# Expert tiles in bodies of two, with rings of two buffers

## What was changed

The rings of tokens, weights, activations and results shrink from four buffers to two, the body from four tiles to two, and gathers run four tiles ahead where they ran six. The loop covers bodies 2 to I - 3, with two bodies unrolled at each end, where I is now half the number of tiles. ScalarE's order changes: within a step it copies the weights of tile n + 2 first, then the tokens of n + 3, then activates n + 2; before, it copied the tokens of n + 3, activated n + 2 and copied the weights of n + 4 last. The waits that guard a buffer are written with RT and RX, so `activate(n + 2)` now waits for `down_proj(n)` (before, for `down_proj(n - 2)`), and `copy_w(n + 2)` waits for `up_proj(n)` (as `copy_w(n + 4)` did).

```diff
-    RX, RT, AHEAD = 4, 4, 6
+    RX, RT, AHEAD = 2, 2, 4
     I = N // RX
...
             body(0)
-            with eng.Fori(1, I - 1) as i:
+            body(1)
+            with eng.Fori(2, I - 2) as i:
                 body(i)
-            body(I - 1, end=True)
+            body(I - 2)
+            body(I - 1)
+
+        def exists(n):
+            return not isinstance(n, int) or n < N
...
@@ tensor
-                def body(i, end=False):
+                def body(i):
                     for u in range(RX):
                         n = RX * i + u
                         e = expert_of(n)
-                        if not end or u + 2 < RX:
+                        if exists(n + 2):
                             up_proj(n + 2, u + 2)
-                        if not end or u + 3 < RX:
+                        if exists(n + 3):
                             turn_x(n + 3, u + 3, i + (u + 3) // RX)
                         down_proj(n, u, e)
...
@@ scalar
-                        if not end or u + 3 < RX:
+                        if exists(n + 2):
+                            copy_w(n + 2, u + 2)
+                        if exists(n + 3):
                             copy_x(n + 3, u + 3)
-                        if not end or u + 2 < RX:
+                        if exists(n + 2):
                             activate(n + 2, u + 2)
-                        if not end or u + 4 < RX:
-                            copy_w(n + 4, u + 4)
                 copy_w(0, 0)
                 copy_x(0, 0)
                 copy_w(1, 1)
                 copy_x(1, 1)
                 activate(0, 0)
-                copy_w(2, 2)
                 copy_x(2, 2)
                 activate(1, 1)
-                copy_w(3, 3)
                 groups(act, body)
```

More of the change, by code:

```diff
@@ L861, in _ @@
                 up_proj(0, 0)
-                turn_x(2, 2, 0)
+                turn_x(2, 0, 1)
                 up_proj(1, 1)
@@ L923, in body @@
                         n = RX * i + u
-                        if m.b1 is not None and (not end or u + 2 < RX):
+                        if m.b1 is not None and exists(n + 2):
                             es.append(expert_of(n + 2))
```

## What the kernel has to compute

```python
h = gelu(einsum('td,edh->teh', flat, W1))            # layer 0: top 1, no biases
h = gelu(einsum('bsd,edh->bseh', x, w1) + b1)        # layer 1: top 2, biases b1 and b2
h = relu(xf @ W1[e] + b1[e]); y = h @ W2[e] + b2[e]  # layer 3: top 2, biases b1 and b2
```

## Where the time went without the edit

| | before |
|---|---|
| median of 3 runs | 1865.11 us (1859.33 to 1867.15) |
| profiled execution | 1856.92 us, span 1854.9 us |
| granted TensorE clock, mean of the span | 0.838 |
| TensorE matmul busy | 1258.0 us (68%) |
| VectorE busy | 906.8 us (49%) |
| GpSimd busy | 826.1 us (45%) |
| ScalarE busy | 574.6 us (31%) |
| `up_proj` matmuls, line 838 | 1472, 211.4 us, 288 ns mean |
| `down_proj` matmuls, line 846 | 1472, 202.5 us, 281 ns mean |
| `copy_w`, line 872 | 184, 113.7 us, 618 ns mean |
| `activate` with bias, line 887 | 144, 90.8 us, 630 ns mean |

### One profiled run, no edit

The page is one execution under the profiler, slowest core; times in us unless marked ns, Lnnn a source line. Parts: engine busy times, 40 slices in busy tenths (PEclk is TensorE's granted clock), DMA queues, the critical chain, the costliest instruction groups (busy, mean ns, idle before and its releaser), DMA issues. The chain is left out here.

```text
span 1854.9 us, 31409 instructions
## 1 busy us (share of the span) xinstructions
PE 1258.0 (68%) x8737; PEld 1013.3 (55%) x8739; DVE 906.8 (49%) x2263; ACT 574.6 (31%) x1090; POOL 826.1 (45%) x915
## 2 busy tenths in 40 slices
PE   4375855466665238888165758999579998678881
PEld 1365755356665228777154434655347874367771
DVE  3243114355555763333765784533358883633334
ACT  3013521111112106554132322222144454145550
POOL 4114754233332117777111436888554431067771
PEclk9557985688888559999587988999889999689996
DMA  3004123311110041111400313555400000411115
GB/s 101 8 24 140 51 71 67 57 36 37 34 35 23 0 151 49 51 51 51 105 1 9 86 46 70 113 96 111 88 9 1 0 0 7 148 41 52 51 51 146
DMA packets 132690, 105.10 MB, mean 57 GB/s; under 512 B 26506, under 2 KB 114954, under 8 KB 132490
## 3 DMA queue, kind: packets, MB, share of 16 engines
q1 hardware_dynamic: 99042, 63.91, 12.9%
q0 software_dynamic: 23040, 33.06, 8.0%
q10 hardware_dynamic: 10544, 7.34, 1.3%
HBM read 74.64 MB, written 29.62 MB: 56 GB/s over the span
## 5 line engine op out<-in xcount | busy, mean ns | idle before, releaser
L838 PE MATMUL psum<-f_xsT,f_w1e 128*128 128x128 f32 x1472 | 211.4, 288 | 52.7 <-issue 27.2
L805 POOL DMA_INDIRECT f_xs<-d_xn,f_src x184 | 178.2, 969 | 139.2 <-SPq L801 84.1
L838 PEld LDWEIGHTS psum<-f_xsT,f_w1e 128*128 128x128 f32 x1472 | 183.3, 196 | 77.3 <-issue 41.1
L809 POOL DMA_INDIRECT d_y<-f_y,f_dst x184 | 181.5, 986 | 63.3 <-issue 52.8
L846 PE MATMUL psum<-f_w,f_hT 128*128 x1472 | 202.5, 281 | 0.0
L917 DVE TENSOR_TENSOR f_hpre<-psum,f_b 128x512 f32<-128x512 f32 x144 | 99.6, 691 | 196.8 <-PE psum L838 112.9
L846 PEld LDWEIGHTS psum<-f_w,f_hT 128*128 128x128 f32 x1472 | 178.3, 192 | 5.8 <-issue 0.2
L365 PE MATMUL psum<-ident,xn 128*128 128x128 f32 x256 | 47.5, 360 | 186.1 <-DVE xn L338 186.1
L365 PEld LDWEIGHTS psum<-ident,xn 128*128 128x128 f32 x256 | 40.0, 188 | 192.8 <-ACT xn L379 187.2
L872 ACT COPY f_w1e<-f_w 128x512 f32 x184 | 113.7, 618 | 91.2 <-PEq L1389 56.4
L1249 PE MATMUL psum<-a_vb,a_pt 128*128 (+1 forms) x512 | 84.5, 333 | 84.0 <-DVE a_pt L1271 84.0
(11 more groups left out here) (428 smaller groups left out, 2647.4 us busy)
## 6 DMA issues: line engine op xcount, KB each, us to landing
a_mb<-d_m SPq DMA_DIRECT2D x128, 64.0 KB, 2.5
d_xn<-xn SPq DMA_DIRECT2D x3, 2048.0 KB, 9.4
f_yback<-d_y SPq DMA_DIRECT2D x10, 512.0 KB, 5.2
f_yback<-d_y ACTq DMA_DIRECT2D x10, 512.0 KB, 6.0
f_w<-in_L_ffn_W SPq DMA_DIRECT2D x2, 2048.0 KB, 15.6
a_v<-in_ctx SPq DMA_DIRECT2D x4, 1024.0 KB, 10.9
f_wg<-in_WgT SPq DMA_DIRECT2D x16, 256.0 KB, 2.8
f_wu<-in_WuT SPq DMA_DIRECT2D x16, 256.0 KB, 3.1
```

The source lines that it names most:

```text
L805: nc.gpsimd.indirect_dma_start(xs[:, u % RX, :], None, k.d_xn, bass.IndirectOffsetOnAxis(m.src[:, n:n + 1], 0)).then_inc(gathered[u % RX], 16)
L809: nc.gpsimd.indirect_dma_start(k.d_y, bass.IndirectOffsetOnAxis(m.dst[:, n:n + 1], 0), y[:, u % RT, :], None).then_inc(scattered[u % RT], 16)
L838: last = nc.tensor.matmul(BH[u % 2][:, s * P:(s + 1) * P], w1e[:, u % RT, s * P:(s + 1) * P], xsT[:, u % 2, :], start=True, stop=True)
```

## On the chip

The kernel now needs 12.6% more time.

The kernel after takes 2098.84 us (median of 8 runs, 2095.71 to 2108.42) against 1865.32 us before (median of 8 runs). The ratio is 1.126, with a 95% interval from 1.124 to 1.128: the change costs 233.5 us.

The account below looks back on a forecast made before the run. The prediction took a ring through TensorE and ScalarE as the bound: 3.7 us plus 0.2 us of boundary, 3.9 us a tile instead of 2.58, 245 us more over 184 tiles. Forecast 2110 us, range 2050 to 2210 us.

Parts of the forecast that it names:

- The closed ring through TensorE and ScalarE: Per tile after the change: TensorE's work, activation, gap, weight copy and two handovers follow one another, 3.7 us.
- The boundary between loop bodies: Now every two tiles: TensorE's 0.7 us idle is hidden, ScalarE's branch leaves 0.4 us, 0.2 us a tile.
- TensorE sets the pace: Kernel before, where the change acts: TensorE bounds the loop at 2.58 us a tile, 2.16 us of it up, turn and down.
- The prediction's way to a faster kernel: Layers stay TensorE-bound despite smaller rings; shorter code saves 0.7 us pauses of 46 bodies: 1833 us; faster by over 0.5%: 0.02.
- With two buffers they no longer can: ScalarE's activation and weight copy, run ahead with four buffers, now wait on TensorE: 3.9 us a tile instead of 2.58.
- Gathers and scatters have more room: GpSimd's gathers and scatters, about 2 us a tile, have more room than before in the slower loop.
- Halved bodies save nothing on this path: Loop bodies of two tiles instead of four bring no saving on the path through TensorE and ScalarE.
- VectorE's 2.64 us of idle time at a boundary: Before VectorE's bias at a body boundary: still ends before the down projection that the activation waits for.
- The clock: TensorE, pausing 1.5 us in every tile, could be granted a lower clock, adding time; range given more room above than below.

## Looking back

### Why the prediction was right, and where it was not

The forecast was 2110 us and the measured time 2098.84 us. The measured cause is a relay between TensorE and ScalarE: every up projection waits for a weight copy, which stands behind an activation in ScalarE's order, which waits for work that TensorE and VectorE have only just done. The trace after has 289.8 us of TensorE's idle time before up projections, all ended by that copy, against 52.7 us before. With the copy put ahead of the activation in the kernel after, and nothing else changed, the kernel took 1968.36 us. With the change's order on ScalarE put alone into the kernel before, and all its rings of four kept, it took 2034.22 us, so the order by itself costs 172 us of the 233.5; the other 62 to 65 us came when the smaller rings, the shorter lead of the gathers and the smaller bodies were added to it.

- **The closed ring through TensorE and ScalarE, put at 3.7 us a tile** (2.16 us of TensorE, 0.63 of activation, 0.09 of gap, 0.62 of copy, two handovers of 0.1) was right: 3.65 us between up projections of one body.
- **The boundary between loop bodies, put at 0.2 us a tile**, was right in kind and a little large: 3.97 against 3.65 us every second tile is 0.16 us a tile, from 0.39 us of ScalarE's idle time before its copy. Together 3.81 us, where 3.9 was put. Over 184 tiles the 0.09 us are 17 us less than forecast; the ends of the layers and the rest of the kernel give some of it back, and 11 us are left.
- **"TensorE sets the pace" before the change** was wrong. GpSimd did. In a stretch of 143.63 us in layer 1 it was busy for 109.50 us and idle only in the 0.30 us before each of its instructions; a gather and a scatter make 2.56 us a tile. TensorE's up projections came every 1.9 us at the start of that layer, where the gathers were ahead. The rate of 2.58 us had been read between two body starts of TensorE, and so it was right although its owner was not. "GPSIMD Engine Reference", section "8. Key points", of the Trainium skill calls GpSimd the "only option" for indirect and gather DMAs; the trace shows all 368 gathers and scatters of these layers there, and no run puts one elsewhere. The prediction's way to a faster kernel, 1833 us by fewer pauses of TensorE, would have had the 2.56 us of GpSimd against it.
- **"With two buffers they no longer can"** (activation and weight copy run ahead) put the whole loss on the smaller rings, and that is the step that failed in part, though the time came out. It is true of the activation, which waits for the down projection in the trace after. But the weight copy's place and lead, one step later than before, cost 172 us in the kernel before with all rings of four (2034.22 us). In the layers with biases the ring of two for activations mainly decides which wait the relay has in it: 3.65 us a tile after, against 3.41 to 3.55 us with rings of four. In layer 0, which has no bias to wait for, the smaller rings do cost: with bodies of four and the change's order, 24 tiles took 88.62 us with rings of two and 69.36 us with rings of four. So the copy behind the activation makes the relay, and the smaller rings lengthen it.
- **"Gathers and scatters have more room"** held for the kernel after, where GpSimd waits for results 85.0 us in the stretch of layer 1 and TensorE for no gather. It hid that the shorter lead is a limit of its own: with the tokens' ring of two and gathers four ahead alone, the kernel before took 1956.87 us, 94.5 us more. Behind the slower relay no wait of TensorE shows it, but it is what stops a cure: with the order mended the time stays at 1968.36 us, and with bodies of four at 1972.97 us, of which four token buffers and gathers six ahead gave back 56 us.
- **"Halved bodies save nothing on this path"** was right: they cost 0.16 us a tile. Going back to bodies of four gained 2.79 us over 24 tiles of layer 0. In the other layers a lower granted clock (0.85 and 0.80) outweighed the gain, and the kernel took 2149.82 us.
- **VectorE's 2.64 us of idle time at a boundary** was put as off the path in the kernel after, and was: every wait of up projections there names the weight copy.
- **The clock.** The prediction left more room above than below, in case a TensorE that pauses was granted less. It did not move: 1.00 in the stretches of all three layers, before and after.

The losses do not add. Order alone costs 172 us and the tokens' lead alone 94.5 us, 266 us together, while the whole change costs 233.5 us, as each tile waits for the longer of the chains: GpSimd's own work of 2.57 us, gather and scatter with the shorter lead of about 3.05 us, the relay of 3.81 us. So 2098.84 us was forecast from the right chain, with its cause put on the rings more than the order.

### What to carry to other kernels

Where an engine works in order, the place of a copy in its stream matters as much as the number of buffers: write down for each operation what the one ahead of it waits for, and close the rings this makes between engines. An engine whose idle time is a constant gap before every instruction, with no wait for another engine, is saturated at a modest busy share (here 76%, 109.50 of 143.63 us); find it before naming what sets the pace. A mended chain uncovers the next one, so forecast a cure from the second-longest chain and not from the old time.

### What the runs showed of the hardware

The granted clock can differ between two kernels with nearly the same work and nearly the same pauses on TensorE. In the kernel after, with bodies of two, the layers with biases had 1.00. With bodies of four and the same orders and rings they had 0.85 and 0.80: single tiles ran at the 1.2 GHz level, with 1.91 us for a down projection of 1.06 us, and the kernel took 2149.82 us where the boundaries saved should have made it faster than 2098.84 us. All 25 falls came in the tile right behind a pause of 1.90 us at a loop boundary, of which there were 28; the kernel after pauses 1.80 us at its boundaries. Bodies of four alone do not bring this: with rings of four and the change's order the longest pause was 1.81 us and the clock 1.00. "TensorE: Matmul & The Clock Gate", section "Part 1: The HAM clock gate", of the Trainium skill says that throttled is the default state and that activity releases it; falls behind the longest pauses agree with that. The length of one pause alone does not settle it, as with only the tokens' ring and lead shortened the clock fell behind pauses of 1.73 and 1.77 us. No run varied the pause alone, so the cause stays open.

VectorE idles 2.63 to 2.82 us with no releaser before its first bias of a loop body where it isn't held by TensorE, in bodies of two as of four. It is the costliest boundary of the three engines that loop: TensorE's is 0.7 us, ScalarE's 0.39 to 0.48 us behind an activation. Yet it hardly moved the time. With the weight copy ahead and bodies of two, layer 0, which has no bias, ran at 3.01 us a tile (72.34 us for 24) and layer 1 at 3.11 us (173.93 us for 56), so all that the biases add there is 0.10 us a tile.
